# Weight splits spread over other steps of an attention pipeline ahead of a mixture of experts

### What is the reference?

```python
def reference(x, ...):                       # x: (16, 256, 14, 14) float32
    x = conv_block(x)                        # 1x1, 3x3, 1x1 convolutions, batch norms, residual, relu
    t = to_tokens(x)                         # 16 images x 196 tokens x 256
    t = t + attention(layernorm(t))          # 16 heads of 16, softmax of q over d and of k over tokens, context form
    t = t + experts(layernorm(t))
    return from_tokens(t)

def experts(flat):                           # 3136 tokens, E = 8 experts, top 2
    probs = softmax(flat @ gate_w + gate_b)
    top_p, top_i = top_k(probs, 2)
    comb = ...                               # top_p / sum(top_p), scattered to (tokens, E)
    for e in range(E):
        h = gelu(flat @ w1[e] + b1[e])       # 256 -> 1024
        out = out + comb[:, e:e+1] * (h @ w2[e] + b2[e])
    return out
```

### Which lines change?

`SPLIT_AT` maps a step to the matrix whose cast lies in it. Before, step n had matrix n + 2 for n = 0 to 13. Now steps 0 to 5, 7, 9, 11, 13, 15, 16, 17 and 18 have matrices 2 to 15. VectorE's subtraction stays one step later, in its steps 1 to 6, 8, 10, 12, 14, 16, 17, 18 and 19. The first expert's weights load in steps 19 to 23, where it was 14 to 18.

```diff
 EARLY = 2
+SPLIT_AT = dict(zip((0, 1, 2, 3, 4, 5, 7, 9, 11, 13, 15, 16, 17, 18), range(EARLY, UNITS)))
+LAST_SPLIT = max(SPLIT_AT)
@@ SyncE
             for n in range(SLOTS_A):
-                if n + EARLY < UNITS:
-                    split_step(n + EARLY)
+                if n in SPLIT_AT:
+                    split_step(SPLIT_AT[n])
@@ SyncE
-                if n == UNITS - EARLY:
+                if n == LAST_SPLIT + 1:
                     for a in range(2):
                         sp.wait_ge(s_split[a], 16 * UNITS // 2)
-                if UNITS - EARLY <= n <= UNITS - EARLY + WPARTS:
-                    load_part(0, n - UNITS + EARLY)
+                if LAST_SPLIT < n <= LAST_SPLIT + 1 + WPARTS:
+                    load_part(0, n - LAST_SPLIT - 1)
@@ ScalarE
-                if n + EARLY < UNITS:
-                    split_leading(n + EARLY)
+                if n in SPLIT_AT:
+                    split_leading(SPLIT_AT[n])
@@ VectorE
-                if EARLY <= n - 1 + EARLY < UNITS:
-                    split_rest(n - 1 + EARLY)
+                if n - 1 in SPLIT_AT:
+                    split_rest(SPLIT_AT[n - 1])
```

### What did one profiled run look like?

The page is one execution under the profiler, slowest core; times in us unless marked ns, Lnnn a source line. Parts: engine busy times, 40 slices in busy tenths (PEclk is TensorE's granted clock), DMA queues, the critical chain, the costliest instruction groups (busy, mean ns, idle before and its releaser), DMA issues.

```text
span 762.7 us, 14999 instructions
## 1 busy us (share of the span) xinstructions
PE 628.5 (82%) x3898; PEld 549.3 (72%) x3899; DVE 499.1 (65%) x1669; ACT 337.7 (44%) x738; POOL 259.9 (34%) x236
## 2 busy tenths in 40 slices
PE   6651688988988985338999998979999999899992
PEld 3641577867776874227988897869889889789882
DVE  1788699899999997744564564635555555555551
ACT  1644677776664532003444343434444334344340
POOL 6220122123544554611442342323343333333321
PEclk9886799999998997559999999989999999999997
DMA  9390898877848241351226555372472643732221
GB/s 279 110 331 0 330 329 290 297 263 262 280 175 292 71 144 55 95 203 22 43 35 203 131 151 173 83 207 62 104 227 35 199 126 51 228 87 42 43 30 14
DMA packets 44137, 116.38 MB, mean 153 GB/s; under 512 B 6268, under 2 KB 32832, under 8 KB 37952
## 3 DMA queue, kind: packets, MB, share of 16 engines
q1 hardware_dynamic: 32800, 100.84, 38.2%
q0 software_dynamic: 10752, 14.92, 11.7%
q10 hardware_dynamic: 544, 0.13, 0.1%
HBM read 68.19 MB, written 47.68 MB: 152 GB/s over the span
## 4 chain that ended last, share of the span: by engine, by line
PE 41%; DMA 5%; issue 4%; DVE 3%; DVEq 2%; POOL 1%; ACT 0%; ACTq 0%; POOLq 0%
PE ps L903 35%; DMA xr<-normalised_rows,ids 5%; PE ps L930 4%; PE ps L896 2%; DVE hTl L1455 1%; DVE yb L1482 1%; DVE ys L1487 1%; DVEq L1468 1%; POOL out L504 1%; DVEq L1464 0%; ACTq L662 0%; DVE wsel L1496 0%; POOL xr L495 0%; DVEq L1482 0%; ACT hTh L686 0%
## 5 line engine op out<-in xcount | busy, mean ns | idle before, releaser
L504 POOL DMA_INDIRECT out<-ys,ids_add x56 | 88.3, 1576 | 250.2 <-DVE meta L1499 139.3
L903 PE MATMUL ps<-wset,hTh 128*128 x896 | 160.0, 280 | 7.1 <-DVE hTl L1455 7.1
L903 PEld LDWEIGHTS ps<-wset,hTh 128*128 128x128 f32 x896 | 139.8, 188 | 15.0 <-issue 11.0
L903 PE MATMUL ps<-wset,xrTh 128*128 x448 | 148.9, 414 | 0.9 <-issue 0.2
L680 ACT ACTIVATE hb<-hb 128x512 f32<-128x512 f32 x112 | 70.5, 632 | 134.8 <-DVE hb L1476 134.5
L903 PE MATMUL ps<-wset,hTl 128*128 x448 | 124.8, 278 | 0.0
L1482 DVE TENSOR_TENSOR yb<-ps,bset 128x256 f32<-128x256 f32 x56 | 23.8, 425 | 120.7 <-PE ps L903 120.7
L903 PEld LDWEIGHTS ps<-wset,xrTh 128*128 128x128 f32 x448 | 83.3, 195 | 18.8 <-issue 3.2
L1476 DVE TENSOR_TENSOR hb<-ps,bset 128x512 f32<-128x512 f32 x112 | 76.1, 687 | 26.2 <-PE ps L903 25.3
L903 PE MATMUL ps<-wset,xrTl 128*128 x224 | 90.5, 404 | 0.0
L686 ACT CAST hTh<-ps 128x512 fp32r<-128x512 f32 x112 | 60.3, 589 | 67.4 <-PE ps L930 67.4
(11 more groups left out here) (195 smaller groups left out, 1067.7 us busy)
## 6 DMA issues: line engine op xcount, KB each, us to landing
split_weights<-wset SPq DMA_DIRECT2D x16, 2048.0 KB, 7.4
wset<-split_weights SPq DMA_DIRECT2D x32, 1024.0 KB
wset<-in_ew SPq DMA_DIRECT2D x16, 1024.0 KB, 10.5
bset<-in_eb SPq DMA_DIRECT2D x8, 640.0 KB
normalised_rows<-rows SPq DMA_DIRECT2D x8, 404.2 KB
img<-in_x SPq DMA_DIRECT2D x8, 392.0 KB, 6.5
out<-img SPq DMA_DIRECT2D x16, 196.0 KB
xr<-normalised_rows,ids POOLq DMA_INDIRECT x56, 2.9
```

Source lines behind the costliest of these rows:

```text
L504: pool.indirect_dma_start(out, bass.IndirectOffsetOnAxis(ids_add[:, r % 2, :], 0), ys[:, r % 2, :], None, compute_op=ALU.add).then_inc(s_a ...
L903: last = pe.matmul(dst, rows_k[:, k * 128:(k + 1) * 128], wset[:, bass.ds(column(k) + rest, width)], start=(k == 0 and n == 0), stop=(k == ...
```

### What were the times without the change?

| | us |
|---|---|
| median of 3 runs | 758.39 |
| the runs | 758.39, 767.32, 757.21 |
| profiled execution: time, span | 764.49, 762.7 |
| TensorE busy | 628.5 (82%) |
| VectorE busy | 499.1 (65%) |
| ScalarE busy | 337.7 (44%) |
| GpSimd busy | 259.9 (34%) |

### Did it help?

The kernel now needs 0.66% more time.

| | median us | runs | ratio to before, 95% interval |
|---|---|---|---|
| before | 759.41 | 12 | |
| changed | 763.88 | 12 | 1.0066, 1.0034 to 1.0097 |

The change costs about 5 us (2.6 to 7.4). The profiled execution of the changed kernel spans 762.0 us, against 762.7 us before. A single profile can differ by several us from the next of the same kernel, so the profiles serve for stretches and the medians for totals. The ratio is between the fast runs, which are all but one of before (767.32 us).

What follows compares the result with a forecast made beforehand. VectorE was taken to bound the stage, TensorE close behind. 6.6 us off in the middle and 6 us on late gave net near 0, give or take 3: 758 us, range 752 to 765, within 2% at 0.95.

Steps and rivals of the forecast that it cites:

- 6 us on in the late steps: VectorE's steps 16 to 19 each gain one subtraction of 2.28 us and together grow by 6 us.
- The term of step 19: Stretch of step 19, where VectorE was said to have more room: 0.6 us longer for the gained subtraction.
- What bounds the stage, VectorE with TensorE close behind: Stage with the splits: VectorE bounds it, TensorE close behind, so either stops the shortened middle stretches.
- 6.6 us off in the middle: VectorE's steps 7, 9, 11 and 13 each lose one 2.28 us subtraction: 1, 1.8, 1.5 and 2.3 us off.
- Everything but VectorE's subtraction put at nothing: All fourteen splits stay, so no work goes; the net sums only the stretches that lose or gain a VectorE subtraction.
- The late weight loads are harmless: First expert's load, five steps later, should be over in time: more than 50 us remain before the first expert product.
- The strongest way to slower: Steps 17 to 19: chain outlasts them, holding up ScalarE and VectorE; late loads run beside the gather: 5 us on, 763.

### Why was the prediction wrong?

It forecast 758 us, no change, in a range of 752 to 765; the medians are 759.4 before and 763.9 after, a ratio of 1.0066 (1.0034 to 1.0097). The time lies in the range, but the kernel became slower beyond the measurement's uncertainty, which the forecast did not say.

**The main cause.** The change takes four subtractions of 2.28 us out of middle steps of 11 to 16 us and lays four into VectorE's steps 16 to 19, which are 8 to 13 us long. There they cost more than the middle gives back. With these four late ones cut to 64 columns the changed kernel took 757.1 us for 763.9; by the ratios to before, 0.9951 against 1.0066, they cost 8.8 us, uncertain by about 3 us (6.8 by the medians, and 5.5 by steps 16 to 19 of the two profiles). The relief in the middle does not cover that and the other losses named below: with only the four middle subtractions cut to 64 columns in the kernel before, it took 0.9907 of before's time, 7.1 us less.

**6 us on in the late steps, the step that failed.** The prediction charged 1.0, 2.1, 2.3 and 0.6 us for the subtractions of steps 16 to 19. In the profiles these steps became 0.3, 2.2, 3.0 and 3.6 us longer, 9.1 in all. The term of step 19 was mis-sized most, 0.6 for 3.6: the prediction took it that VectorE has more room there (it was busy for 5.97 of 7.7 us) and that its idle time would take up the subtraction. But that idle time lies behind the subtraction, in waits for TensorE, and TensorE waits for what VectorE writes behind the subtraction: 4.00 us where it waited 1.89. The subtraction delays both engines by nearly its full length. TensorE's products behind that wait then take 2.00 us for 1.13, and VectorE still waits 2.5 and 1.7 us for TensorE's products between 262 and 294 us.

**What bounds the stage, VectorE with TensorE close behind: right up to step 17 and not enough behind it.** In step 17 VectorE was busy for 10.83 of 11.0 us of the changed kernel. In step 19 it was busy for 8.03 of 11.3, and a chain of waits through both engines set the length.

**6.6 us off in the middle: right in size.** The relief alone measured 7.1 us. In the changed kernel the stretch from step 7 to step 16, each taken at VectorE's residual sum, was 6.7 us shorter in its profile (119.9 to 113.2 us), and 5.8 in that with the late subtractions cut. Of these, 1.2 us came in step 15, where no subtraction moved.

**Everything but VectorE's subtraction put at nothing: wrong, by about 3.4 us.** With its late subtractions cut the changed kernel stood at 0.9951 of before, against 0.9907 for the kernel before with the middle ones cut; the medians are 4.3 us apart. The prediction had no term for this. The profiles show two places. In the late steps 18 and 19 the first of the two kernels took 9.5 and 10.4 us, against 8.3 and 7.7 before, at a granted clock of 0.82 and 0.67 for 1.00. In the middle it took 114.1 us from step 7's residual sum to step 16's, with TensorE busy for 103.4 us, where the other took 111.7 us with TensorE busy for 101.1:

```profile
132.40:244.10 111.70, 101.13 (x643) 87.79 (x642) 103.91 (x479) 77.61 (x165) 43.19 (x40) 0.97 0.76 268
```

Part of it is TensorE's clock. TensorE around VectorE's step 9, first in the kernel before:

```profile
156.05 1.56 PE L789 MATMUL ps<-xT,wq 128*128 128x196 f32 x8 [0.82 <-ACT vT L610]
...
159.71 1.13 PE L810 MATMUL ps<-qn,ekt 98*128 98x128 f32 x8 [0.93 <-DVE img L1168]
160.68 1.89 PE L778 MATMUL ps<-wq,xT 128*98 128x256 f32 x8
```

and in the changed kernel, where a wait for ScalarE comes 1.6 us ahead of the wait for VectorE, and not 3.7 us ahead:

```profile
155.31 0.64 PE L801 MATMUL ps<-ident,ek 128*98 128x128 f32 x4 [0.95 <-ACT ek L619]
156.88 1.18 PE L812 MATMUL ps<-qn,ekt 98*128 98x128 f32 x8 [0.93 <-DVE img L1170]
157.86 3.57 PE L780 MATMUL ps<-wq,xT 128*98 128x256 f32 x8
```

The same eight products take 3.57 us for 1.89, at the lower of the clock's two levels (1.2 for 2.4 GHz). A second part may be VectorE's one-hot rows, which GpSimd held up more often in the changed kernel (the last section has the rows): twelve of them took 6.4 us for 4.4 in the middle steps. How the 3.4 us divide between these is not shown: no run changed the one without the other. ScalarE's late casts may have a hand in the clock of step 18: with them cut as well it stayed at 1.00 in the profile and the step took 8.4 us. But those runs stood at 0.9981 of before (0.9955 to 1.0006), no lower than 0.9951, so it is not shown that this gains anything.

**The late weight loads are harmless: right.** With the kernel before's splits and the first expert's load in steps 19 to 23, the time was 0.9984 of before (0.9957 to 1.0011).

**The strongest way to slower, the chain of store, reload, cast and subtraction: it named about the right time (763 us) for the wrong reason.** With the last four matrices' loads and stores cut to 64 columns the kernel still took 763.8 us, and the late steps stayed as long.

In the runs' terms: 7.1 us off for the middle subtractions, 8.8 on for the late ones, 3.4 on for all else that moved, 5.1 us slower in all. The three are taken from ratios of the same four kernels, so it is no check that they add up, and each is uncertain by about 3 us. By the profiles alone the late steps and the middle make 9.1 less 6.7, 2.4 us slower, just under the 2.6 to 7.4 us that the runs allow; where the rest lies is open.

### What carries over to other kernels?

When work of the bounding engine is moved between steps, compare how busy that engine is in each step, not how much other work has ended there. Late steps of a pipeline have fewer stages, but here VectorE was at 90 to 99% in three of the four. Busy share is not enough, though: the fourth was at 78% and grew most, because the moved work lay ahead of something that TensorE waited for. Take off only the idle time that lies right where the work is put, and look at what stands behind it in the engine's order and who waits for that. And do not take the neighbours' part of a moved job as free, since its place also decides when TensorE stands idle and at which clock it goes on.

### What did the hardware show that was not expected?

GpSimd's one-hot columns waited for VectorE's subtraction. Four of these GpSimd instructions took 4.1 to 4.2 us in the kernel before, in which they never met a subtraction. In the changed kernel two groups took a whole subtraction longer, and one a part of it. One of the two (start us, us, engine, line, operation):

```profile
189.95 6.39 POOL L294 TENSOR_SCALAR hot_col<-iotf,place,tokid 98x200 fp32r<-98x200 f32 x4 [2.19 <-PE ps L872]
```

```profile
193.24 2.28 DVE L1176 TENSOR_TENSOR wset<-wset 128x2048 fp32r<-128x2048 f32 x1
```

6.39 us is 4.1 plus one whole subtraction of 2.28 us, and the longest single one of the 56 took 3.35 us where 1.03 is the median. But two later subtractions began while such an instruction ran, and neither was longer for it:

```profile
281.81 1.04 POOL L294 TENSOR_SCALAR hot_col<-iotf,place,tokid 98x200 fp32r<-98x200 f32 x1
282.41 2.25 DVE L1176 TENSOR_TENSOR wset<-wset 128x2048 fp32r<-128x2048 f32 x1
```

The Trainium skill, "SBUF — State Buffer", section "Who interferes with whom", says that a VectorE `tensor_tensor` with both inputs in SBUF contends with GpSimd's reads; this trace agrees where the two met as in the first pair. The section also says that issue order decides who blocks. Here the GpSimd instruction of 3.35 us is shown to start about 0.2 us ahead of the subtraction and was yet the one that waited (the profile's times on GpSimd are rough).

It goes the other way as well. Four of VectorE's one-hot rows took 0.85 us in the kernel before, and 1.87 us in the changed one, where one of them met GpSimd's addition to `img` and took 1.29 us for 0.27:

```profile
190.49 0.85 DVE L281 TENSOR_SCALAR hot_row<-iotf,place 98x128 fp32r<-98x128 f32 x4
```

```profile
184.96 1.87 DVE L283 TENSOR_SCALAR hot_row<-iotf,place 98x128 fp32r<-98x128 f32 x4
185.46 1.28 POOL L464 TENSOR_TENSOR img<-img,bo 98x512 f32<-98x512 f32 x1 [5.33 <-ACT xh L590]
```

This delays the engine that bounds the stage. What either effect cost the kernel, no run isolates.
